# Splitting the second layer's weights inside the attention block, and making the first tile's norms there

**Trace summary.** One profiled execution on the slowest core, in us unless ns is written; L12 is line 12 of the kernel. 1 busy time (PEld: TensorE's weight loads), 2 busy tenths in 40 slices (PEclk: granted clock), 3 DMA queues, 4 the chain that ended last, 5 costly groups with the idle time before them and its releaser, 6 DMA issues. The chain is left out here.

```text
span 511.1 us, 14150 instructions; the slowest of 8 cores (509.2 to 511.9 us)
## 1 busy us (share of the span) xinstructions
PE 470.6 (92%) x5046; PEld 350.2 (69%) x5046; DVE 429.5 (84%) x913; ACT 433.8 (85%) x883; POOL 262.5 (51%) x244
## 2 busy tenths in 40 slices
PE   1999999998799999999988799999999999999974
PEld 1554444453588878788766578788888888887763
DVE  7789999967688998998967789989989998999652
ACT  4648988886889989999978889899999999988663
POOL 4507000034676755677536677556776767655500
PEclk9999999999999999999999999999999999999995
DMA  7639700000332431342621236312425232323210
GB/s 197 185 69 256 229 1 2 1 1 3 88 90 77 122 83 26 101 124 62 161 76 27 68 85 189 96 47 80 126 74 158 66 84 66 113 80 83 55 30 11
DMA packets 22996, 44.65 MB, mean 87 GB/s; under 512 B 4944, under 2 KB 7264, under 8 KB 22640
## 3 DMA queue, kind: packets, MB, share of 16 engines
q1 hardware_dynamic: 21728, 41.90, 30.6%
q0 software_dynamic: 480, 1.40, 0.8%
q10 hardware_dynamic: 720, 0.46, 0.3%
HBM read 19.23 MB, written 0.13 MB: 38 GB/s over the span
## 5 line engine op out<-in xcount | busy, mean ns | idle before, releaser
L1112 POOL TENSOR_TENSOR rotn<-rot,rnorm 128x512 f32<-128x512 f32 x82 | 84.9, 1046 | 46.0 <-ACT rnorm L1344 42.3
L1108 POOL TENSOR_TENSOR rot<-rot 128x512 f32<-128x512 f32 x40 | 51.1, 1278 | 61.9 <-DVE rot L1162 61.7
L775 ACT ACTIVATE prob<-ps_e 128x512 f32<-128x512 f32 x128 | 69.3, 596 | 5.1 <-PE ps_e L875 3.5
L699 DVE TENSOR_REDUCE part<-banks 128x2 f32<-128x1024 f32 x54 | 63.5, 1219 | 3.0 <-PE banks L825 2.6
L1364 ACT ACTIVATE kT<-turns,halves 128x512 f32<-128x512 f32 x84 | 53.5, 696 | 9.6 <-PE turns L1423 8.5
L1434 PE MATMUL banks<-w_hi,x_hi 128*128 128x512 f32 x120 | 56.9, 474 | 3.5 <-issue 2.8
L1162 DVE TENSOR_TENSOR rot<-banks,tab 128x256 f32<-128x256 f32 x156 | 58.0, 413 | 0.0
L1159 DVE TENSOR_TENSOR rot<-banks,tab 128x512 f32<-128x512 f32 x78 | 53.3, 683 | 4.4 <-POOL tab L1095 2.2
L1423 PE MATMUL turns<-ident,rotn 128*128 128x128 f32 x328 | 47.2, 276 | 7.7 <-POOL rotn L1112 5.8
L1101 POOL TENSOR_TENSOR rot<-rot 128x512 f32<-128x512 f32 x38 | 48.0, 1283 | 4.4 <-DVE rot L1162 4.4
L1434 PE MATMUL banks<-w_hi,x_lo 128*128 128x512 f32 x120 | 47.9, 399 | 0.0
(11 more groups left out here) (187 smaller groups left out, 1128.6 us busy)
## 6 DMA issues: line engine op xcount, KB each, us to landing
big<-big SPq DMA_DIRECT2D x120, 128.0 KB, 2.3
w_raw<-in_lqkv SPq DMA_DIRECT2D x18, 512.0 KB, 4.8
big<-big SPq DMA_DIRECT2D x80, 64.0 KB, 2.0
wo_sb<-in_lwo SPq DMA_DIRECT2D x6, 512.0 KB, 6.7
w_sb<-in_lw SPq DMA_DIRECT2D x6, 384.0 KB, 6.8
ks<-w_hi SPq DMA_DIRECT2D x6, 256.0 KB, 5.1
w_sb<-in_lw SPq DMA_DIRECT2D x6, 192.0 KB, 7.2
xin<-in_x_all SPq DMA_DIRECT2D x4, 256.0 KB, 5.2
```

The lines of the kernel that those rows point to most:

```text
L699: dve.tensor_reduce(part[:, n % 2, i // CHUNK, :, i % CHUNK:i % CHUNK + 1], ps_s[:, u % SRING], AX.X, ALU.max).then_inc(v_max, 1)
L775: act.activation(prob[:, u % PSLOTS], ps_e[:, ESLOT["exp", u] % ERING], ACT.Exp, scale=GD ** -0.5).then_inc(a_exp, 1)
L1108: pool.tensor_tensor(rot[:, 1, HEADS[h]], rot[:, 1, HEADS[h]], rot2[:, 1, HEADS[h]], ALU.add).then_inc(g_addk[h], 1)
L1112: pool.tensor_tensor(rotn[:, part, HEADS[h]], rot[:, part, HEADS[h]], rnorm[:, part, HEADS[h]].unsqueeze(2).broadcast_to([P, PAIRS, HD]), ...
```

**Old kernel.**

- time, median of 3 runs: 514.1 us (513.81 to 515.22)
- time of the profiled execution: 513.85 us
- its span, slowest core: 511.9 us
- PE busy: 470.6 us (92%)
- DVE busy: 429.5 us (84%)
- ACT busy: 433.8 us (85%)
- POOL busy: 262.5 us (51%)
- stage D's first matmul starts at: 127.3 us

**Computes.**

```python
def attn_layer(x, Wqkv, qs, ksc, Wo):          # of each of the six layers
    q, k, v = jnp.split(x @ Wqkv, 3, -1)       # Wqkv: 128 x 3072; then 16 heads of 64
    q, k, v = (sh(q), sh(k), sh(v))
    q = l2norm(q) * qs
    k = l2norm(k) * ksc
    q = q * cos * scale + rotate_half(q) * sin * scale
    k = k * cos / scale + rotate_half(k) * sin / scale
    out = local_attention(q, k, v)             # windows of 32, softmax of q.k * 8
    return out @ Wo

xn = _layernorm(x)
s = _L0_attn_ref(xn, Wv, Wk, Wq, Wo, bo)       # full attention over 2048 keys
for i in range(6):
    h = attn_layer(shift_tokens(h), ...) + h   # h starts as xn
    h = ffn_layer(shift_tokens(h), ...) + h
out = x + s * _silu(h)
```

**Modification.** Of the split of layer 1's weights, nothing is left in stage D. In stage B, ScalarE converts one share in each of the duos 2, 3 and 4, in two halves of 512 columns, one behind the sixth exponential of the duo and one behind the tenth; GpSimd subtracts each share in four pieces. The norms of the first tile's queries are made on ScalarE just before the last duo's output is saved, those of its keys at the end of stage B; GpSimd's multiplication of the first half of the queries is also made at the end of stage B. The four tiles that this needs, and the semaphores, live through both stages. Layers 2 to 5 are split as before.

```diff
@@ constants and helpers
+NEXT_SPLIT = 2
+NORMS = (("a_clq", "a_lnq", "a_nq"), ("a_clk", "a_lnk", "a_nk"))
@@ stage_b, gpsimd, behind first["tab"]
+            for share in range(SHARES):
+
+                pool.wait_ge(weights["w_split_hi"], SHARES + share + 1)
+                pool.wait_ge(v_mcols, NEXT_SPLIT + share + 2)
+                for at_col in range(share * INNER, (share + 1) * INNER, LOW_PIECE):
+                    cols = slice(at_col, at_col + LOW_PIECE)
+                    last = pool.tensor_tensor(weights["w_lo"][:, 1, cols], weights["w_raw"][:, cols],
+                                              weights["w_hi"][:, 1, cols].bitcast(F32), ALU.subtract)
+                last.then_inc(weights["w_split_lo"], 1)
             pool.wait_ge(v_mcols, DUOS)
@@ stage_b, gpsimd, behind the additions of rot and rot2
+            heads = slice(0, PAIRS)
+            pool.wait_ge(first["a_nq"], 1)
+            pool.wait_ge(first["g_addq"][0], 1)
+            pool.tensor_tensor(first["rotn"][:, 0, heads], first["rot"][:, 0, heads],
+                               first["rnorm"][:, 0, heads].unsqueeze(2).broadcast_to([P, PAIRS, HD]),
+                               ALU.mult).then_inc(first["g_mulq"][0], 1)
             pool.wait_ge(g_memset, 2)
@@ stage_b, scalar
+            def next_high(n, k):
+                share = n - NEXT_SPLIT
+                if not 0 <= share < SHARES:
+                    return
+                cols = slice(share * INNER + k * BANK, share * INNER + (k + 1) * BANK)
+                if k == 0:
+                    act.wait_ge(weights["w_in"][share], 32)
+                if (share, k) == (0, 0):
+                    for g in range(1, HGROUPS):
+                        act.wait_ge(k_in[g], 16 * len(KEY_PARTS))
+                half = act.activation(weights["w_hi"][:, 1, cols], weights["w_raw"][:, cols], ACT.Copy)
+                if k == 1:
+                    half.then_inc(weights["w_split_hi"], 1)
+
             def save_o(n):
+                if n == DUOS - 1:
+                    first_norms(0, first["v_ssq"])
                 act.wait_ge(p_pv, UNITS * (n + 1))
                 act.activation(oacc[:, n], ps_o[:], ACT.Copy).then_inc(a_oacc, 1)
+
+            def first_norms(part, summed):
+
+                cl, ln, done = (first[name] for name in NORMS[part])
+                clamped, lognorm, tiny = (first[name] for name in ("clamped", "lognorm", "tiny"))
+                for h in range(2):
+                    act.wait_ge(summed[h], 1)
+                act.activation(clamped[:, part], first["ssum"][:, part], ACT.Relu, bias=tiny[:, 0:1]).then_inc(cl, 1)
+                act.wait_ge(cl, 1)
+                act.activation(lognorm[:, part], clamped[:, part], ACT.Ln, bias=tiny[:, 1:2]).then_inc(ln, 1)
+                act.wait_ge(ln, 1)
+                act.activation(first["rnorm"][:, part], lognorm[:, part], ACT.Exp, scale=-0.5).then_inc(done, 1)
 
-                 (exponentials, 4, 1, duo), (exponentials, 5, 1, duo), (exponentials, 6, 1, duo),
-                 (exponentials, 7, 1, duo), (exponentials, 8, 1, duo), (exponentials, 9, 1, duo),
+                 (exponentials, 4, 1, duo), (exponentials, 5, 1, duo), (next_high, 0, 1, duo), (exponentials, 6, 1, duo),
+                 (exponentials, 7, 1, duo), (exponentials, 8, 1, duo), (exponentials, 9, 1, duo), (next_high, 1, 1, duo),
                  (exponentials, 10, 1, duo), (exponentials, 11, 1, duo), (exponentials, 12, 1, duo)))
+            first_norms(1, first["v_ssk"])
@@ stage_d
-            return (l + 1, share) if l + 1 < DEPTH and share < SHARES else None
+            return (l + 1, share) if 0 < l < DEPTH - 1 and share < SHARES else None
@@ stage_d, gpsimd
             def normalize_q(n, h):
+                if (n, h) == (0, 0):
+                    return
                 pool.wait_ge(a_nq, at(n))
@@ stage_d, scalar
             def norms_q(n):
+                if n == 0:
+                    return
                 act.wait_ge(v_const, 4)
...
             def norms_k(n):
+                if n == 0:
+                    return
                 act.wait_ge(v_const, 4)
```

More of the change, by code:

```diff
@@ L86 @@
 PARAMS = 8
-PAIRED = ("p_q", "p_k", "a_sqq", "a_sqk", "v_ssq", "v_ssk", "v_rotq", "v_rotk", "g_addq", "g_addk")
+PAIRED = ("p_q", "p_k", "a_sqq", "a_sqk", "v_ssq", "v_ssk", "v_rotq", "v_rotk", "g_addq", "g_addk", "g_mulq")
+NORMS = (("a_clq", "a_lnq", "a_nq"), ("a_clk", "a_lnk", "a_nk"))
 def need(eng, sem, value):
@@ L148, in build @@
             "tab": keep("tab", [P, 4, HD]),
-        }
+            "clamped": keep("clamped", [P, 2, NH]),
+            "lognorm": keep("lognorm", [P, 2, NH]),
+            "rnorm": keep("rnorm", [P, 2, NH]),
+            "rotn": keep("rotn", [P, 2, NH, HD]),
+        }
+        for names in NORMS:
+            for name in names:
+                first[name] = persistent.enter_context(nc.semaphore(name))
         for name in ("v_xhi", "v_xlo", "v_const", "g_tab"):
@@ L953, in stage_d @@
         rot, rot2, sq, ssum = (first[n] for n in ("rot", "rot2", "sq", "ssum"))
-        p_q, p_k, a_sqq, a_sqk, v_ssq, v_ssk, v_rotq, v_rotk, g_addq, g_addk = (first[n] for n in PAIRED)
+        p_q, p_k, a_sqq, a_sqk, v_ssq, v_ssk, v_rotq, v_rotk, g_addq, g_addk, g_mulq = (first[n] for n in PAIRED)
+        (a_clq, a_lnq, a_nq), (a_clk, a_lnk, a_nk) = ([first[n] for n in names] for names in NORMS)
         ot = sb("ot", [P, OWN])
[L956 to L959, removed]
+        rotn, clamped, lognorm, rnorm = (first[n] for n in ("rotn", "clamped", "lognorm", "rnorm"))
         qT = sb("qT", [P, PAIRS, P])
@@ L989, in stage_d @@
             pair(f"a_{n}") for n in ("v", "carry", "kT", "qT", "exp", "pT", "oT"))
-        a_lnk, a_lnq, a_nk, a_nq, a_ysq, a_lnv, a_rstd, a_gelu = (
-            sem(f"a_{n}") for n in ("lnk", "lnq", "nk", "nq", "ysq", "lnv", "rstd", "gelu"))
+        a_ysq, a_lnv, a_rstd, a_gelu = (sem(f"a_{n}") for n in ("ysq", "lnv", "rstd", "gelu"))
         (v_max, v_sub, v_den, v_rden, v_on) = (
             pair(f"v_{n}") for n in ("max", "sub", "den", "rden", "on"))
-        a_clk, a_clq, v_y, v_yn0, v_yn, v_hid, v_edge, v_x = (
-            sem(n) for n in ("a_clk", "a_clq", "v_y", "v_yn0", "v_yn", "v_hid", "v_edge", "v_xD"))
-        g_mulq, g_mulk = (pair(f"g_{n}") for n in ("mulq", "mulk"))
+        v_y, v_yn0, v_yn, v_hid, v_edge, v_x = (sem(n) for n in ("v_y", "v_yn0", "v_yn", "v_hid", "v_edge", "v_xD"))
+        g_mulk = pair("g_mulk")
         block = ctx.enter_context(nc.Block())
```

**Effect.** New time over old: 1.0044, so close to no change.

The changed kernel takes 517.14 us (median of 10 runs) against 514.9 us (10 runs): 1.0044 of the time before, 95% interval 1.0031 to 1.0056. It is slower by 0.44%, 2.2 us, where 1.8 us less were forecast. Some executions are slow as a whole (one of these ten took 569.48 us), and the ratios are worked out from fast runs alone, so they need not be the quotient of the medians.

The account below looks back on a forecast made before the run. The prediction took VectorE and ScalarE as close to their limit in the attention and ScalarE as fullest in the layers. Its terms, 1.7 + 0.4 - 2.1 - 1.8 = -1.8 us, gave 512.3 us, within 509.6 to 515.2 us.

Parts of the forecast that it names:

- The cost in the attention: Attention, duos 2 to 4: one 1.08 us conversion on ScalarE in each loses 0.3 to 1.1 us, 1.7 us in all.
- the slack: Attention, once per pair of heads: ScalarE's 0.8 us wait for turned maxima would take most of a 1.08 us conversion.
- The return in the tiles: Layers: three conversions gone from ScalarE, the fullest engine, give back 0.7 us each, 2.1 us.
- The head: Start of the layers: norms and first multiplication already made, TensorE's 1.24 us wait for normalized queries shrinks; 1.8 us gained.
- The block's end: End of the attention's block: norms before the last save and a multiplication behind GpSimd's last addition add 0.4 us.
- The way to a slower kernel that the prediction named: Attention conversions cost 4 us; tiles return 0.3 us each, head 1 us: 516.6 us; chance of slower by over 0.3%: 0.17.

**Why the prediction was wrong.**

The prediction was 512.3 us, 1.8 us faster; measured were 517.14 against 514.9 us, 2.2 us slower. The main cause is shown by taking it away: ScalarE's conversions of weights cost the attention 2.04 us, and when GpSimd makes them instead, each pair of heads takes 10.47 us again and the kernel 1.0007 of the time before instead of 1.0044 (514.42 us, with the kernel before at 514.24 us beside it). In return the layers give back 0.4 us. The second cause is a fall of TensorE's clock at the join of the two blocks, 1.2 to 1.3 us on the cores that have it.

| part | forecast | measured |
|---|---|---|
| conversions on ScalarE in the attention | +1.7 us | +2.04 us |
| longer end of the attention's block | +0.4 us | +0.29 us (2.24 to 2.53) |
| conversions gone from three tiles of the layers | -2.1 us | -0.4 us |
| norms and first multiplication made early | -1.8 us | -0.86 us |
| fall of TensorE's clock behind the join | none | +1.2 to +1.3 us, on 5 of 8 cores |
| sum | -1.8 us | +1.1 us without the fall, +2.3 us with it |

**The cost in the attention: nearly right in size, 1.7 us against 2.04, but the slack was none.** The forecast took the 0.8 us in which ScalarE waits once in each pair of heads, for maxima that TensorE has turned, as slack that would take up most of a conversion. It isn't: the wait is 0.9 us after the change as well. ScalarE's exponentials free the ring that TensorE writes, TensorE makes VectorE's scores in the same queue, VectorE's last maximum releases the turn, and ScalarE waits for that turn. That is how the program orders it; a delay of ScalarE in mid-duo travels round this loop, and VectorE's idle time grew with it, from 0.62 to 1.29 us in one pair of heads, beside the same 9.85 us of work. Of 1.3 us of conversion, 0.68 us came out as a longer time for the pair.

**The return in the tiles: wrong, and the largest miss, 1.7 us.** It said that ScalarE, 14.63 us busy of 15, sets the pace of the layers, so that each conversion taken away gives 0.7 us. In the same row TensorE was fuller still, 14.99 of 15 us. Timeline of core 1 in the kernel before, second tile:

```profile
150.32 1.11 ACT L1295 ACTIVATE w_hi<-w_raw 128x1024 fp32r<-128x1024 f32 x1
...
150.62 0.66 PE L1423 MATMUL turns<-ident,rotn 128*128 128x128 f32 x4
...
151.31 1.28 ACT L1364 ACTIVATE kT<-turns,halves 128x512 f32<-128x512 f32 x2
```

and of core 1 in the changed kernel:

```profile
151.66 0.66 PE L1478 MATMUL turns<-ident,rotn 128*128 128x128 f32 x4
...
152.35 1.26 ACT L1419 ACTIVATE kT<-turns,halves 128x512 f32<-128x512 f32 x2 [0.82 <-PE turns L1478]
```

The keys' copy (`kT`) starts 0.69 us behind the start of TensorE's transposes (`turns`) in both. The conversion ran while ScalarE had to wait for those transposes; with it gone, the same time is an idle 0.82 us. From the third tile's table (`tab`, which GpSimd makes once for each tile) to the fifth's the two kernels take 36.15 and 36.14 us, with two conversions in the first (at 150.32 and 167.40 us) and none in the second. Core 1 before, then after:

```profile
148.82 0.74 POOL L1095 TENSOR_TENSOR tab<-rope_sb,scales 128x256 f32<-128x256 f32 x1
...
184.97 0.73 POOL L1095 TENSOR_TENSOR tab<-rope_sb,scales 128x256 f32<-128x256 f32 x1
```

```profile
149.88 0.73 POOL L1144 TENSOR_TENSOR tab<-rope_sb,scales 128x256 f32<-128x256 f32 x1
...
186.02 0.74 POOL L1144 TENSOR_TENSOR tab<-rope_sb,scales 128x256 f32<-128x256 f32 x1
```

A busy share of 97% did not mean that ScalarE's work was on the path. With the weights' part alone (layer 1's split moved, the norms left where they were) the kernel still took 1.0031 of the time before. The 0.4 us that did come back belong to the first tile: there the transposes ended 0.15 us into the conversion, and the conversion held up the copy for the rest of its time. The one wait that the prediction had read for this, 0.97 us of a weight load, stood in this first tile; the other two conversions were priced like it without a row of their own.

**The head: half as large as forecast.** With the first tile's norms and first multiplication moved alone, the stretch from the block's first matmul to the third tile fell from 21.5 to 20.64 us; 1.8 us were forecast. The wait of 1.24 us of TensorE for the normalized queries is gone, and the first transposes start 1.41 us sooner behind the block's first matmul (2.07 instead of 3.48 us), but the projection behind them starts only 0.87 us sooner (3.02 instead of 3.89 us). GpSimd's products now start with the block, and its table is made beside VectorE's split of the next tile's input. Core 1 before, then after:

```profile
129.43 0.29 DVE L1153 TENSOR_TENSOR x_lo<-XS,x_hi 128x128 fp32r<-128x128 f32 x1
...
131.21 0.48 PE L1434 MATMUL banks<-w_hi,x_hi 128*128 128x512 f32 x1
```

```profile
131.70 0.73 POOL L1144 TENSOR_TENSOR tab<-rope_sb,scales 128x256 f32<-128x256 f32 x1
131.85 0.72 DVE L1204 TENSOR_TENSOR x_lo<-XS,x_hi 128x128 fp32r<-128x128 f32 x1
...
132.64 0.19 PEld L1489 LDWEIGHTS banks<-w_hi,x_hi 128*128 128x128 f32 x1 [0.56 <-ACT big L1346]
```

The subtraction takes 0.72 us, to just behind the end of GpSimd's table; in the kernel before, where GpSimd was idle at that moment, it took 0.29 us. The program has the next tile's projection wait for it, and the projection starts 0.1 us behind its end at 132.57 us. The profile puts this wait down to ScalarE's copies (`big`), whose second ends at the same moment; in the kernel before, the projection started while the second still ran, so only the first is needed. That the overlap with GpSimd makes the subtraction longer is read from the trace; it wasn't tried by itself. The Trainium skill, "SBUF — State Buffer", section "Who interferes with whom", states that a VectorE instruction with two inputs in SBUF contends with a GpSimd instruction that reads SBUF; the subtraction has two such inputs, and the trace agrees, 0.72 against 0.29 us.

**The block's end: right.** 0.29 us more from the last save to the next block, against 0.4. It comes with the norms: 2.53 us with them moved alone, 2.24 us with the weights' part alone, as before.

**The clock: not foreseen.** On five of eight cores the granted clock fell to its lower level at the join, where TensorE was idle for 1.65 us (1.37 before): between 0.3 us ahead of the new block's first matmul and 1.0 us behind its start. The slowest of eight cores sets the time. With five matmuls put into this idle time no core of 16, in two kernels, had the fall, and beside the conversions on GpSimd that brought the time from 1.0007 (0.9995 to 1.0018) to 0.9981 (0.9969 to 0.9992). Without GpSimd's conversions the five matmuls gave 1.0033 (1.0020 to 1.0046), which the changed kernel's 1.0044 (1.0031 to 1.0056) overlaps. One reason is that the slowest core has other falls too: about 150 us behind the join, one that costs 0.8 to 1.5 us of its core's time is on five cores of the kernel before and on three of the changed one, where core 6 (513.9 us) has both and core 4 (513.8 us) only the later one. The Trainium skill, "TensorE: Matmul & The Clock Gate", section "HAM oscillation — how this bites in real kernels", describes that TensorE's clock drops in a wait and that the work behind it then starts at the lower level. The trace agrees on one of the five cores, number 3, whose granted clock was 0.50 from 129.3 to 129.6 us with the first matmul at 129.62 us; on the other four that matmul started at the higher level. What remains open is why one core falls and another doesn't: with the weights' part alone four cores fell with a wait of 1.37 us, the length with which no core fell in the kernel before. So the length of the wait alone does not settle it; whether the moment of the wait does was not tried by itself.

**The way to a slower kernel that the prediction named** came to 516.6 us, near the measured time, but by other terms: 4 us for the conversions in the attention, twice the measured 2.04, against 0.9 us back from the tiles and 1 us from the head, where 0.4 and 0.86 us came. It had no fall of the clock, so that its sum came close is partly luck.

**What to carry to other kernels.**

Before you count what a removed instruction gives back, look at what its engine waits for directly behind it: if that wait ends with another engine's work, the instruction filled a hole and its removal gives nothing, however full the engine is. Likewise a short idle time inside a loop of engines (ring, scores, maxima, turn) is not slack, since a delay elsewhere in the loop moves it along. Work that has to go into a stage where three engines are nearly full goes to the one that is idle, here GpSimd; and where all engines are joined, a few matmuls that nothing reads can keep TensorE's clock up, as they did here on all 16 cores that had them.

**What the runs showed of the hardware.**

- GpSimd converted 1024 columns of 128 partitions from float32 to the rounded format in 1.43 us, in four pieces, hardly slower than ScalarE's 1.3 us in two halves; its two-input subtraction of the same columns took 2.79 us.
- A fall of TensorE's clock at the join cost 1.2 to 1.3 us of one core's time in the changed kernel, and 0.8 us with the weights' part alone (21.89 against 21.11 us); what makes the difference was not looked into.
- Cores with the same program fall or don't fall in the same execution, and falls in the layers occur in the kernel before too: core 1 shows a mean granted clock of 0.79 in the stretch below, core 0 shows 1.00.

```profile
278.00:286.00 8.00, 6.26 (x30) 5.19 (x30) 4.32 (x10) 6.49 (x14) 5.74 (x5) 0.79 0.21 68
```
